# Layer 0's attention weights: the fp32r high part written by ScalarE instead of GpSimd

## What was changed

The rounding of `alpha` to `alpha_hi` leaves GpSimd's `alpha_split` and becomes `alpha_hi_tile` on ScalarE, four times in a step. Tile 0 is rounded between `exps(2)` and the tiles of `g_hi`, tile 1 behind `exps(3)`, tile 2 between the second and third tile of `v_hi`, and tile 3 at the end of ScalarE's step. GpSimd then only subtracts, once `alpha_hi_ready` says that ScalarE has written the tile. In the first step of the pipeline (`at.is_step(-2)`) ScalarE had rounded tile 3 alone before; now it rounds all four, and the semaphore `alpha3_hi_made` falls away. The diff also drops empty lines, left out here.

```diff
-        alpha3_hi_made, alpha3_split = sem("alpha3_hi_made"), sem("alpha3_split")
+        alpha3_split = sem("alpha3_split")
...
@@ scalar engine, step(at)
+                def alpha_hi_tile(t):
+
+                    if at.live(2):
+                        wait(act, alpha_ready, at.tile(2, t))
+                        if t == 0:
+                            wait(act, ty1_done, at.done(0))
+                        act.activation(alpha_hi[:, s2, t, :], alpha[:, t, :], ACT.Copy).then_inc(alpha_hi_ready, 1)
+
...
                 exps(1)
                 exps(2)
+                alpha_hi_tile(0)
                 if at.live(1):
                     g_tiles()
                 exps(3)
+                alpha_hi_tile(1)
                 if at.is_step(-2):
-
-                    wait(act, alpha_ready, at.done(2))
-                    act.activation(alpha_hi[:, s2, T - 1, :], alpha[:, T - 1, :], ACT.Copy).then_inc(alpha3_hi_made, 1)
+                    alpha_hi_tile(2)
+                    alpha_hi_tile(3)
...
                         act.activation(v_hi[:, t, 0:D], V[t][:, 0:D], ACT.Copy).then_inc(v_hi_ready, 1)
+                        if t == 1:
+                            alpha_hi_tile(2)
+                    alpha_hi_tile(3)
...
@@ vector engine, step(at)
-                    dve.wait_ge(alpha3_hi_made, 1)
+                    wait(dve, alpha_hi_ready, at.done(2))
...
@@ gpsimd
             def alpha_split(at, t):
-                wait(pool, alpha_ready, at.tile(1, t))
-                wait(pool, ty1_done, at.done(-1))
-                pool.sem_inc(passed, 1)
-                hi(alpha_hi[:, at.slot(1), t, :], alpha[:, t, :]).then_inc(alpha_hi_ready, 1)
                 wait(pool, alpha_hi_ready, at.tile(1, t))
...
                         wait(pool, alpha_lo_ready, at.tile(1, T - 2))
-                        pool.sem_inc(alpha_hi_ready, 1)
                         pool.sem_inc(alpha_lo_ready, 1)
```

## The computation

```python
def layer0(X, A, Wv, bv, aw, ab, Wk, bk):        # K = 3 hops
    Xw = X @ Wv + bv
    sj, si = Xw @ aw[:d, 0], Xw @ aw[d:, 0]
    e = leaky_relu(sj[:, None, :] + si[:, :, None] + ab[0], negative_slope=0.2)
    alpha = A * exp(e)
    transition = alpha / (sum(alpha, axis=-1, keepdims=True) + 1e-12)
    H, Xk = 0, X
    for k in range(3):
        H = H + Xk @ Wk[k] + bk[k]
        Xk = transition @ Xk
    return relu(H)

def layer1(x, adj, ...):
    q, k, v = x @ Wq.T + bq, x @ Wk.T + bk, x @ Wv.T + bv
    w = adj * exp(q @ k.T)
    return (w / sum(w, axis=2, keepdims=True)) @ v

x = layernorm(x + layer0(x, adj, ...))
x = layernorm(x + layer1(x, adj, ...))
```

## The kernel as it stood

| | |
|---|---|
| median of 3 runs | 659.2 us (658.98 to 660.24) |
| span of the profiled execution | 659.9 us |
| PE busy | 633.5 us (96%) |
| PEld busy | 576.5 us (87%) |
| DVE busy | 594.0 us (90%) |
| ACT busy | 312.0 us (47%) |
| POOL busy | 378.8 us (57%) |
| mean granted TensorE clock | 0.989 of full speed |
| POOL `alpha_hi`, 63 operations | 53.9 us, 856 ns each |
| POOL `alpha_lo`, 63 operations | 101.7 us, 1614 ns each |

### Profiler output for the unedited kernel

The page is one execution under the profiler, slowest core; times in us unless marked ns, Lnnn a source line. Parts: engine busy times, 40 slices in busy tenths (PEclk is TensorE's granted clock), DMA queues, the critical chain, the costliest instruction groups (busy, mean ns, idle before and its releaser), DMA issues.

```text
span 659.9 us, 12832 instructions
## 1 busy us (share of the span) xinstructions
PE 633.5 (96%) x4240; PEld 576.5 (87%) x4240; DVE 594.0 (90%) x1456; ACT 312.0 (47%) x643; POOL 378.8 (57%) x455
## 2 busy tenths in 40 slices
PE   4898999999999999999999999999999999999995
PEld 3787998989989898998989899898988989899884
DVE  5879999898998989899898989989899898989986
ACT  0426435463554536454453554545355453645524
POOL 2537458294674838568374765828467483843733
PEclk9988999999999999999999999999999999999998
DMA  8500210402204040030403004040220404011001
GB/s 285 185 1 33 97 33 1 160 1 69 93 1 160 0 157 2 30 129 0 159 0 119 39 0 159 0 159 0 76 82 0 159 0 159 0 40 56 9 26 64
DMA packets 12311, 45.25 MB, mean 69 GB/s; under 512 B 1536, under 2 KB 3584, under 8 KB 10240
## 3 DMA queue, kind: packets, MB, share of 16 engines
q1 hardware_dynamic: 12288, 44.97, 18.9%
HBM read 36.57 MB, written 8.39 MB: 68 GB/s over the span
## 4 chain that ended last, share of the span: by engine, by line
PE 60%; DVE 19%; issue 10%; POOL 6%; ACT 2%; DMA 1%; SPq 0%; POOLq 0%; DVEq 0%; ACTq 0%
PE bank L386 33%; PE bank L432 12%; PE bank L434 6%; DVE alpha L860 4%; DVE alpha L867 4%; POOL alpha_lo L1108 3%; POOL alpha_hi L1035 3%; PE bank L370 2%; PE bank L375 2%; PE bank L354 2%; PE bank L371 2%; DVE shared L919 1%; DVE g_lo L998 1%; DVE x1t_lo L730 1%; DMA shared<-in_ab_dram 1%
## 5 line engine op out<-in xcount | busy, mean ns | idle before, releaser
L386 PE MATMUL bank<-y_hi,alpha_hi 128*128 128x256 f32 (+1 forms) x512 | 147.5, 288 | 4.0 <-POOL alpha_lo L1108 2.2
L386 PE MATMUL bank<-y_hi,alpha_lo 128*128 128x256 f32 (+1 forms) x512 | 145.4, 284 | 0.0
L386 PE MATMUL bank<-y_lo,alpha_hi 128*128 128x256 f32 x512 | 145.1, 283 | 0.0
L1052 POOL TENSOR_SCALAR var<-mv 128x2 f32<-128x2 f32 x64 | 18.8, 293 | 166.4 <-DVE mv L897 150.2
L386 PEld LDWEIGHTS bank<-y_hi,alpha_hi 128*128 128x128 f32 x512 | 98.1, 192 | 9.5 <-POOL alpha_lo L1108 6.1
L1108 POOL TENSOR_TENSOR alpha_lo<-alpha,alpha_hi 128x512 fp32r<-128x512 f32 x63 | 101.7, 1614 | 5.3
L386 PEld LDWEIGHTS bank<-y_hi,alpha_lo 128*128 128x128 f32 x512 | 97.9, 191 | 0.6
L386 PEld LDWEIGHTS bank<-y_lo,alpha_hi 128*128 128x128 f32 x512 | 98.2, 192 | 0.0
L1035 POOL TENSOR_SCALAR alpha_hi<-alpha 128x512 fp32r<-128x512 f32 x63 | 53.9, 856 | 50.6 <-DVE alpha L867 50.6
L643 ACT ACTIVATE xw<-bank 128x256 f32<-128x256 f32 x64 | 24.4, 381 | 115.1 <-PE bank L432 108.9
L386 PE MATMUL bank<-v_hi,p_hi 128*128 128x258 f32 x256 | 74.8, 292 | 0.4 <-DVE p_lo L730 0.4
(11 more groups left out here) (120 smaller groups left out, 1872.6 us busy)
## 6 DMA issues: line engine op xcount, KB each, us to landing
adj_sb<-in_adj_t_dram SPq DMA_DIRECT2D x16, 1024.0 KB, 6.1
xt<-in_x_t_dram SPq DMA_DIRECT2D x16, 512.0 KB, 6.8
x_sb<-in_x_dram SPq DMA_DIRECT2D x16, 512.0 KB, 5.0
out_dram<-shared SPq DMA_DIRECT2D x15, 512.0 KB, 3.0
shared<-in_w_all_dram SPq DMA_DIRECT2D x3, 256.0 KB, 4.6
out_dram<-shared SPq DMA_DIRECT2D x2, 256.0 KB, 2.0
x_bv<-in_bk_dram SPq DMA_DIRECT2D x1, 384.0 KB, 7.2
shared<-in_wq_bq_dram SPq DMA_DIRECT2D x1, 257.0 KB, 7.1
```

Of the source, the lines that this page charges most:

```text
L386: last = pe.matmul(dst[:, 0:y.shape[-1]], a[:, j, nodes(t)], y[:, j, :], start=(j == 0 and n == 0), stop=(j == T - 1 and n == 2))
```

## A guess before measuring

TensorE was taken to bound the kernel; VectorE gains 0.5 us and loses 1.4 us, v_lo comes 0.9 us later, TensorE regains 0.3 us, so 0.5 us a step, 7 us in 14 steps: 665.5 us, range 655 to 670.

## Measured

Slower: a run takes 1.6% more time than it did.

The changed kernel takes 670.8 us (median of 4 runs, 670.21 to 672.33) against 659.2 us before, so it is slower by 11.6 us. The ratio on record, 1.016 with a 95% interval of 1.0134 to 1.0186, is a little lower than that of the two medians (1.018). GpSimd's busy time fell from 378.8 to 314.0 us, ScalarE's rose from 312.0 to 343.0 us, and VectorE's stayed (594.0 and 594.4 us).

A forecast was written before the change was run, and what follows sets the result against it.

The forecast's parts named there:

- TensorE bounds, and a quicker split could give at most some 4 us: TensorE, busy 96% of the span, waits 0.3 us a step for the last alpha_lo; removing that gives about 4 us.
- GpSimd and VectorE don't overlap on these operations; whoever starts second stands: GpSimd's subtractions and VectorE's alpha multiplications share SBUF; the second to start waits, taking 1.67 us against 0.68 us.
- The subtraction of tile 2 gets in ahead of the multiplication of tile 3 by about 0.1 us, which stands for about 1.0 us: GpSimd's subtraction can start at about 337.65, 0.1 us ahead of VectorE's multiplication, which then stands for about 1.0 us.
- The subtraction of tile 1 costs the multiplication of tile 2 some 0.5 us: GpSimd's earlier subtraction of tile 1 catches VectorE's multiplication of tile 2 for some 0.5 us more.
- The maximum of tile 1 gains 0.5 us: Without GpSimd's four roundings, which halt VectorE about 0.5 us once a step, VectorE gains 0.5 us.
- A step is 0.5 us longer, 14 steps give 7 us: v_lo comes 0.9 us later, TensorE gets back 0.3 us; a step grows 0.5 us, 14 steps 7 us.
- The 0.3 us back: TensorE's wait for the last alpha_lo, 0.3 us a step, which the forecast expected TensorE to get back.
- The strongest way to the other side: Tile 3's multiplication still comes first, VectorE loses nothing, the alpha_lo wait goes: about 655.5 us; chance of faster 0.30.
- The rival cause: ScalarE's longer list and its waits for multiplications delay v_hi and layer 1's exponentials: 668 to 671 us; no chance given.

## Review

### Why the prediction was right in direction and short in size

The kernel became 1.6% slower because GpSimd's subtraction (`alpha_lo` = `alpha` - `alpha_hi`) of tile 2, handed its input earlier by ScalarE, now starts ahead of VectorE's multiplication of tile 3, the last alpha tile. The multiplication stands still until the subtraction ends: 1.59 us instead of 0.70 us, in every step in the middle of the run. It lies ahead of `v_lo`, the low part of layer 1's v, in VectorE's list, and TensorE's wait for v_lo rose from 5.8 to 26.6 us. With that one subtraction held back until the multiplication was done (and with it the one of tile 3, which follows it), and nothing else altered, the changed kernel took 657.0 us, where the kernel before took 658.3 us in the same session. The loss of 1.6% was gone.

The forecast was 665.5 us, 6.3 us slower, within 655 to 670 us. The measured 670.8 us is 11.6 us slower and lies just above the upper end. The mechanism was as forecast, and the size of a step's growth was not.

- **TensorE bounds, and a quicker split could give at most some 4 us.** Right in the main. The wait for alpha_lo fell from 6.1 to 1.3 us, so by 4.8 us, and at the new order of operations this gain was more than lost at v_lo.
- **GpSimd and VectorE don't overlap on these operations; whoever starts second stands.** Right. With the subtraction 0.24 us ahead, the multiplication ended 0.54 us behind it. This agrees with the Trainium skill, SBUF — State Buffer, section "Who interferes with whom": a VectorE instruction with two SBUF inputs contends with a GpSimd instruction that reads SBUF, and, for the pair of ports that the two share, "Issue order, not op shape, decides who blocks".
- **The subtraction of tile 2 gets in ahead of the multiplication of tile 3 by about 0.1 us, which stands for about 1.0 us.** Right: ahead by 0.24 us, standing for 0.89 us. That it would come first at all was a close call by the forecast's own 0.1 us. With ScalarE rounding only tiles 2 and 3, so that this was the one new collision, the kernel took 667.2 us.
- **The subtraction of tile 1 costs the multiplication of tile 2 some 0.5 us.** Right on average, and it varies from step to step. It was 0.52 us in one step and 1.11 us (1.79 against 0.68 us) in the next: the subtraction began 0.64 us ahead of the multiplication in the first and 0.05 us ahead in the second, and the closer the two starts, the longer the stand. In the 13 steps in the middle of the run the multiplication took 0.71 to 1.79 us, 1.24 us on average, so it stood for 0.56 us.
- **The maximum of tile 1 gains 0.5 us.** About right: the maxima took 6.1 us less in all, 0.4 us a step.
- **A step is 0.5 us longer, 14 steps give 7 us.** This is the step that fell short: 39.95 against 39.05 us, 0.90 us a step, and 11.6 us in all. The forecast let v_lo come 0.9 us later and gave TensorE 0.3 us back. In the middle of the run the last v_lo ends 14.52 us behind the start of ScalarE's first `x1t_hi` (the high part of layer 1's transposed input) in each step, and before the change it ended 12.95 to 13.66 us behind it, 13.4 us on average: v_lo came about 1.2 us later, not 0.9 us. The 0.3 us back is what is left between these 1.2 us and the 0.9 us of a step. The rest is the forecast's arithmetic. Its losses of 1.0 and 0.5 us make 1.5 us, where it took 1.4 us; 0.9 - 0.3 is 0.6 us, where it took 0.5 us; and 659.2 + 7 is 666.2 us, where it says 665.5 us. Taken as measured, the parts on VectorE are 0.89 + 0.56 - 0.4 = 1.05 us a step. The 0.1 us or so between that and the 1.2 us I have not traced. In TensorE's waits the same sum reads: 20.8 us more for v_lo, and 8.1 us less for alpha_lo, for layer 1's residual and for g_lo.
- **The strongest way to the other side, 655.5 us if the multiplication of tile 3 keeps its place in front.** It didn't come about by itself. Forcing that order with one wait gave 657.0 us, 1.3 us less than the kernel before in the same session, where the forecast had 3.7 us less. TensorE's wait for v_lo was still 13.4 us there, against 5.8 us in the kernel before, and the multiplication of tile 2 still stood (1.04 us in the step that was read).

The rival cause, that ScalarE's longer list of work delays layer 1, was tried by adding the same four roundings to ScalarE in the kernel before, with GpSimd left alone. That took 653.6 us against 658.3 us, so ScalarE's load does not slow the kernel here.

### What to carry to other kernels

Taking work off an engine moves everything behind it forward, and on GpSimd and VectorE that may put an operation just ahead of one that it halts. VectorE's busy time does not show it: it was 594 us both before and after, while its standing moved to a place ahead of what TensorE waits for. Before such a move, lay the two timelines side by side and see which pairs start within a few tenths of a microsecond of each other, in more than one step of a loop; a collision costs VectorE the rest of GpSimd's operation. If the order turns out wrong, one semaphore wait that makes the uncritical operation yield can decide the outcome: here it took the kernel from 1.6% slower to 0.2% faster than before. With that wait, the four roundings taken off GpSimd brought 0.2% in all.

### What the runs showed of the hardware that was not expected

More work on an engine with room made the kernel faster: four extra roundings a step on ScalarE, which is busy for 47% of the span in the kernel before, gave 4.7 us, of which 3.2 us show as TensorE's shorter wait for alpha_lo, since GpSimd's last rounding started 0.16 us ahead of VectorE's product of layer 1, whose exponential came later, and took 0.62 instead of 1.15 us. And not every VectorE operation stands: v_lo, which reads one operand from PSUM, took 0.41 us at 343.53, beside GpSimd's subtraction that ran from 343.49 to 344.77. Its 64 operations took 0.41 us each on average, before and after. This agrees with the Trainium skill, SBUF — State Buffer, section "Who interferes with whom", by which a VectorE instruction with at most one SBUF input, outside the modes that use both ports, does not contend with GpSimd.
